# One block of 128 table rows in every three steps fetched row by row by SyncE in place of a GpSimd gather

## What was changed

The 31 looped steps of each layer run in ten groups of three and one step behind them, on all engines. In the last tile of each group GpSimd issues three gathers in place of four. The fourth block, 128 rows for the last 128 nodes, goes to a buffer of its own, `row_wise`: SyncE reads 16 indices at a time from HBM into registers and issues one 2 KB DMA for each row, once TensorE has freed the buffer. ScalarE and VectorE have the same loop in groups (not shown).

```diff
@@ shared
+        GROUP = 3
+        NGROUPS = (DEG - 1) // GROUP
+        REGS = 16
+
+        def in_groups(eng, step):
+
+            with eng.Fori(0, NGROUPS) as g:
+                for s in range(GROUP):
+                    step(g * GROUP + (s + 1), g, s)
+            for t in range(NGROUPS * GROUP + 1, DEG):
+                step(t, NGROUPS, t - 1 - NGROUPS * GROUP)
@@ SyncE
+            regs = [sp.alloc_register(f"row{i}") for i in range(REGS)]
+            src_block = src.rearrange("(b p t) -> b p t", p=P, t=DEG)[NBLK - 1]
+
+            def rows_one_by_one(layer, g):
+
+                sp.wait_ge(rows_free, g * (GROUP * NT) + (layer * LOOPED + ROWSLOTS))
+                sp.sem_inc(row_wise_turn, 1)
+                for k in range(P // REGS):
+                    with nc.allow_non_contiguous_dma("one index of each of 16 nodes"):
+                        sp.load(regs, src_block[k * REGS:(k + 1) * REGS, bass.ds(g * GROUP + GROUP, 1)])
+                    for i in range(REGS):
+                        p = k * REGS + i
+                        row = sp.snap(regs[i], min_val=0, max_val=N - 1)
+                        sp.dma_start(row_wise[p:p + 1, :], table[layer][bass.ds(row, 1), :]
+                                     ).then_inc(row_wise_landed[layer], 16)
...
+                for k in range(ROWSLOTS):
+                    sp.wait_ge(table_stored[k], 2 * 16 * (layer + 1) * NT // ROWSLOTS)
+                with sp.Fori(0, NGROUPS) as g:
+                    rows_one_by_one(layer, g)
@@ GpSimd
-            def gather_step(layer, t):
+            def gather_step(layer, t, place):
...
-                    for b in range(BPT):
+                    for b in range(BPT - 1 if place == GROUP - 1 and j == NT - 1 else BPT):
...
-                with pool.Fori(1, DEG) as t:
-                    gather_step(layer, t)
+                in_groups(pool, lambda t, group, place: gather_step(layer, t, place))
@@ TensorE
-            def gates_step(layer, t):
+            def gates_step(layer, t, group, place):
...
+                    by_one = place == GROUP - 1 and j == NT - 1
...
-                            last = nc.tensor.matmul(ps[:, bank + q, blk(b)], rows[:, slot, b, blk(q)], ident[:, :],
+                            row_block = row_wise[:, blk(q)] if by_one and b == BPT - 1 else rows[:, slot, b, blk(q)]
+                            last = nc.tensor.matmul(ps[:, bank + q, blk(b)], row_block, ident[:, :],
...
-                    pe.wait_ge(gathered[slot], (16 * BPT) * (layer * LOOPED // ROWSLOTS
-                                                            + (t - 1) * (NT // ROWSLOTS) + j // ROWSLOTS + 1))
+                    short = 1 if slot == ROWSLOTS - 1 else 0
+                    pe.wait_ge(gathered[slot], group * (16 * (BPT * NT // ROWSLOTS * GROUP - short))
+                               + 16 * (BPT * (layer * LOOPED // ROWSLOTS + place * (NT // ROWSLOTS) + j // ROWSLOTS + 1)
+                                       - short * layer * NGROUPS - (1 if by_one else 0)))
+                    if by_one:
+                        pe.wait_ge(row_wise_landed[layer], (group + 1) * (16 * P))
```

More of the change, by code:

```diff
@@ L67, in sage_lstm_resnorm_kernel @@
         rows = sb("rows", [P, ROWSLOTS, BPT, GW])
+        row_wise = sb("row_wise", [P, GW])
         cg = sb("cg", [P, NT + 2, TILE])
@@ L120, in sage_lstm_resnorm_kernel @@
         gather_turn = sem("gather_turn")
+        row_wise_turn = sem("row_wise_turn")
+        row_wise_landed = [sem(f"row_wise_landed{k}") for k in range(LAYERS)]
         rows_free = sem("rows_free")
@@ L398, in all_steps @@
                 first_step(layer)
-                with pe.Fori(1, DEG) as t:
-                    gates_step(layer, t)
+                in_groups(pe, lambda t, group, place: gates_step(layer, t, group, place))
             def h1_by_rows(j):
@@ L533, in all_steps @@
                 act_first(layer)
-                with act.Fori(1, DEG) as t:
-                    act_step(layer, t)
+                in_groups(act, lambda t, group, place: act_step(layer, t))
             all_steps(0)
@@ L654, in all_steps @@
                 state_first(layer)
-                with dve.Fori(1, DEG) as t:
-                    state_step(layer, t)
+                in_groups(dve, lambda t, group, place: state_step(layer, t))
                 h_split((layer + 1) * TILES - 1, NT - 1)
```

## What the kernel has to compute

```python
def _lstm_last(seq, wih, whh, bih, bhh):
    def step(carry, x_t):
        h, c = carry
        g = x_t @ wih.T + h @ whh.T + b
        i, f, gg, o = jnp.split(g, 4, axis=-1)
        c = sigmoid(f) * c + sigmoid(i) * tanh(gg)
        h = sigmoid(o) * tanh(c)
        return ((h, c), None)
    (h, _), _ = jax.lax.scan(step, (h0, h0), seq)
    return h

def _sage_conv(x, src, ...):
    msgs = x[src].reshape(n, d, c)
    aggr = _lstm_last(jnp.swapaxes(msgs, 0, 1), wih, whh, bih, bhh)
    return aggr @ wl.T + bl + x @ wr.T

h = relu(_sage_conv(x, src, ...conv1))
out = _sage_conv(h, src, ...conv2)
return _layernorm(x + out)
```

## The kernel as it stood

| | |
|---|---|
| median time of 3 runs | 2653.77 us (2653.66 to 2654.69) |
| profiled execution, its span | 2650.9 us |
| GpSimd (POOL) busy | 1946.8 us, 73% |
| TensorE (PE) busy | 2383.6 us, 90% |
| VectorE (DVE) busy | 2133.2 us, 80% |
| ScalarE (ACT) busy | 1482.0 us, 56% |
| HBM traffic over the span | 208 GB/s |

### One profiled run, no edit

One profiled execution on the slowest core, in us unless ns is written; L12 is line 12 of the kernel. 1 busy time (PEld: TensorE's weight loads), 2 busy tenths in 40 slices (PEclk: granted clock), 3 DMA queues, 4 the chain that ended last, 5 costly groups with the idle time before them and its releaser, 6 DMA issues.

```text
span 2650.9 us, 42486 instructions
## 1 busy us (share of the span) xinstructions
PE 2383.6 (90%) x14612; PEld 1543.6 (58%) x14612; DVE 2133.2 (80%) x3751; ACT 1482.0 (56%) x2139; POOL 1946.8 (73%) x2062
## 2 busy tenths in 40 slices
PE   7999999999999999999889999999999999999996
PEld 3655555555555555555545555555555555555554
DVE  6988888888888888888788888888888888888887
ACT  3655555555555555555545555555555555555555
POOL 6677777777777777777467777777777777777774
PEclk9999999999999999999999999999999999999998
DMA  8677777777777777777577777777777777777774
GB/s 271 190 210 210 210 210 210 210 210 209 210 210 210 209 210 210 210 210 210 153 232 210 210 210 210 210 210 210 210 210 210 210 209 210 210 210 210 210 210 119
DMA packets 191953, 550.66 MB, mean 208 GB/s; under 512 B 40256, under 2 KB 55232, under 8 KB 191936
## 3 DMA queue, kind: packets, MB, share of 16 engines
q0 software_dynamic: 160768, 524.42, 68.8%
q1 hardware_dynamic: 30352, 25.24, 3.0%
q10 hardware_dynamic: 816, 0.79, 0.1%
HBM read 529.34 MB, written 20.97 MB: 208 GB/s over the span
## 4 chain that ended last, share of the span: by engine, by line
POOL 58%; issue 35%; PE 3%; DMA 2%; DVE 1%; ACT 1%; POOLq 1%; SPq 0%; ACTq 0%; DVEq 0%
POOL rows L280 56%; POOL cg L264 2%; PE ps L342 1%; DMA rows<-table,stage 1%; PE ps L377 1%; DMA idx<-in_src 0%; DVE stage L649 0%; POOLq L274 0%; POOLq L296 0%; PE ps L437 0%; DVE stats L720 0%; PE ps L441 0%; DMA cg<-in_x,idx 0%; DVE h_hi L612 0%; DVE x_in L716 0%
## 5 line engine op out<-in xcount | busy, mean ns | idle before, releaser
L280 POOL DMA_INDIRECT rows<-table,stage x1984 | 1875.4, 945 | 615.9 <-issue 607.0
L377 PE MATMUL ps<-ident,rows 128*128 128x128 f32 x7936 | 1216.3, 276 | 221.1 <-DMA rows<-table,stage 215.3
L377 PEld LDWEIGHTS ps<-ident,rows 128*128 128x128 f32 x7936 | 953.0, 141 | 747.2 <-issue 428.3
L522 ACT ACTIVATE ps<-ps 128x1024 f32<-128x1024 f32 x496 | 500.0, 1008 | 551.2 <-PE ps L342 551.2
L342 PE MATMUL ps<-h_hi,w_hi 128*128 128x512 f16 x2032 | 771.0, 379 | 7.8 <-DVE h_lo L614 6.6
L342 PE MATMUL ps<-h_hi,w_lo 128*128 128x512 f16 x2032 | 770.9, 379 | 0.0
L342 PE MATMUL ps<-h_lo,w_hi 128*128 128x512 f16 x2032 | 770.8, 379 | 0.0
L640 DVE TENSOR_TENSOR fc<-ps,cg 128x512 f32<-128x512 f32 x496 | 342.8, 691 | 404.6 <-ACT ps L522 404.5
L492 ACT ACTIVATE tanc<-cg 128x512 f32<-128x512 f32 x512 | 323.0, 631 | 245.3 <-DVE cg L647 243.2
L528 ACT ACTIVATE ps<-ps 128x512 f32<-128x512 f32 x496 | 288.7, 582 | 248.0 <-PE ps L342 248.0
L647 DVE TENSOR_TENSOR cg<-ps,fc 128x512 f32<-128x512 f32 x496 | 343.2, 692 | 51.6
(11 more groups left out here) (73 smaller groups left out, 403.9 us busy)
## 6 DMA issues: line engine op xcount, KB each, us to landing
rows<-table,stage POOLq DMA_INDIRECT x1984, 3.7
table<-rows SPq DMA_DIRECT2D x32, 512.0 KB, 6.8
x_in<-in_x SPq DMA_DIRECT2D x8, 256.0 KB, 5.1
h_rows<-h_out SPq DMA_DIRECT2D x8, 256.0 KB, 2.3
out<-x_in SPq DMA_DIRECT2D x8, 256.0 KB, 2.3
cg<-in_x,idx POOLq DMA_INDIRECT x32, 6.1
w_in<-in_L_gnn_conv_whh SPq DMA_DIRECT2D x2, 256.0 KB
cg<-h_rows,idx POOLq DMA_INDIRECT x32, 2.7
```

The lines of the kernel that those rows point to most:

```text
L280: nc.gpsimd.indirect_dma_start(rows[:, slot, b, :], None, table[layer], bass.IndirectOffsetOnAxis(stage[:, j, b:b + 1].bitcast(u32), 0)).t ...
L377: last = nc.tensor.matmul(ps[:, bank + q, blk(b)], rows[:, slot, b, blk(q)], ident[:, :], start=b == 0, stop=False, is_transpose=True, ski ...
L522: nc.scalar.activation(ps[:, bank:bank + 2, :], ps[:, bank:bank + 2, :], ACT.Sigmoid, scale=1.0 / Z_SCALE).then_inc(fi_ready, 1)
```

## Timing with the edit

The edit cost 14.3% of the run time.

The kernel became slower: 3032.49 us median (3029.7 to 3037.74, 4 runs) against 2653.79 us (2653.66 to 2654.69, 4 runs), ratio 1.1428, 95% interval [1.1413, 1.1443]. That is 379 us more, in 20 groups 18.9 us each.

The account below looks back on a forecast made before the run. GpSimd's row gathers were taken to bound both loops. One gather fewer in each of 20 groups, 20 x 1.25 = 25 us, with SyncE's added work fitting, gave 2653.8 - 25 = 2629 us, range 2620 to 2700.

Parts of the forecast that it names:

- What bounds the kernel: Both loops: GpSimd's row gathers bound them, 1.25 us each; one fewer per group saves 25 us, added loop work stays hidden.
- The ending chain: Kernel before: the chain that ended last is 91% POOL and its issue gaps together.
- The time that SyncE has: SyncE's block in each group: about 119 us, less some 5 us for the tile, so 114 us.
- The one-row transfers: SyncE's 128 row issues a block: about 0.48 us each, 61 us, with about 0.2 us a row left for address arithmetic.
- The strongest way to the slower side: SyncE's issues: 0.3 us more each, block 125 us, TensorE waits in all 20 groups of about 130 us, end near 2850.
- The register load: SyncE's eight loads a block: 3.1 us each, estimated from the 64 KB index transfer's landing, 25 us together.
- the prediction's own sum: SyncE's block: 61 us of issues and 25 us of loads, 86 us of 114; expected to fit with little room.
- The range: Whole kernel: 2620 to 2700 us, around a likeliest 2629 us.
- the slower outcomes: Whole kernel slower than before: chance 0.30, against 0.64 for faster and 0.06 for the same.
- the full saving: Whole kernel: one gather fewer in each of 20 groups, 25 us, giving 2629 us as the likeliest time.

## Review

### Why the prediction was wrong

The main cause: filling 16 registers of SyncE with indices that lie 128 bytes apart in HBM takes 8.47 us, with the load of the tensor's address 9.8 us. SyncE fetches a block of 128 rows once in a group of three steps, and eight such loads are 78.5 of the 133.4 us that a block takes it. About 112 us are there, so TensorE waits for SyncE's rows in 19 of the 20 groups. With the loads taken out of the groups, and all 2,560 one-row transfers and the regrouped loops kept, the kernel took 2628.6 us instead of 3032.5 us, against 2653.2 us before.

- **What bounds the kernel: right.** GpSimd's gathers were put at 1.25 us each, all on the path, with everything else hidden. Without the loads the kernel fell by 24.6 us for 20 gathers, 1.23 us each (25 was forecast); with groups of four steps, which take 14 gathers from GpSimd, it fell by 17.0 us, 1.21 us each. (The ending chain was said to be 91% GpSimd and issue gaps; the page's two shares add up to 93%, and nothing hangs on it.)
- **The time that SyncE has: right.** About 114 us a block was given (119 less 5 for TensorE's tile). Three steps with one gather less take 118.75 us; the trace shows 5.3 us for the tile and 1.3 us for the last row's landing, which leaves 112. Groups of four steps, one block in 160 us, ended every wait of TensorE for the block of some 133 us, though its loads stayed as slow (8.41 us).
- **The one-row transfers: cheaper than feared.** They were put at 0.48 us each from issues of large transfers, with up to 0.2 us more for address arithmetic. Issue and arithmetic together took 0.43 us (0.225 us the issue), 54.9 us in the block of 133.4. The strongest way to the slower side was said to be dear issues, a block of 125 us and groups of 130 us. The issues were cheap; what was foreseen behind them, TensorE waiting in group after group, came from the loads, and with turns of 141 us.
- **The register load: here it failed.** The eight loads of a block were put at 3.1 us each, 25 us together, from the landing of a 64 KB transfer. But these loads hardly show among the transfers of the DMA engines (195,598 packets with 160 loads, 195,589 with two); SyncE itself stands still for them. A load measured 1.35 us for the tensor's address and 8.47 us for the indices, and eight took 78.5 us, three times the estimate. Put into the prediction's own sum, 78.5 + 54.9 = 133.4 against 112 us, it gives an overrun of 21 us a group.
- **The size follows from it.** A turn of SyncE, 133.4 + 1.3 + 5.3 us and small gaps, is 140.2 us in the one looked at; three steps with one gather less are 118.75 us. The matmuls that read SyncE's rows, with their first and last start, give all turns of a layer: the changed kernel in layers 0 and 1, then the kernel with the loads taken out in layers 0 and 1.

```profile
L414 PE MATMUL ps<-ident,row_wise x40: 272/420/421, 189.2 to 1463.4; 128*128 128x128 f32 x40
L414 PE MATMUL ps<-ident,row_wise x40: 272/352/421, 1683.6 to 2959.7; 128*128 128x128 f32 x40
...
L414 PE MATMUL ps<-ident,row_wise x40: 272/273/273, 182.6 to 1254.6; 128*128 128x128 f32 x40
L414 PE MATMUL ps<-ident,row_wise x40: 272/273/273, 1481.2 to 2553.3; 128*128 128x128 f32 x40
```

  Nine turns took 1274.2 and 1276.1 us in place of 1072.0 and 1072.1: 406 us more in 18 turns, 22.6 each. The first block of layer 0, which starts ahead of the loop, was 6.6 us late, and 7.5 us were won back between the layers and at the end. That is the whole difference of the two profiled executions, 3032.3 - 2627.0 = 405 us.
- **The range was wrong too.** It ended at 2700 us although the sum left 28 us of room beside an estimate for the loads that no row supported. Once the block is late, the kernel loses the overrun in each of 18 turns: by an estimate, four microseconds of it (72 us, against 25 saved) already lead past 2700. So most of the slower outcomes, which were given a chance of 0.30, lay outside the range.

What makes the load dear is not its count. With eight registers in place of 16 a load took 4.14 us, so the strided cost goes by the register, 0.52 to 0.53 us. But 16 neighbouring indices that start at a multiple of 64 bytes took 2.25 us, and with all loads of that kind the kernel reached a ratio of 0.9904 to the kernel before, the full saving. (Such a load names the rows of the wrong nodes, so this tells only the time.) Neighbouring indices from other starts took about 8 us, those from a multiple of 16 bytes about 2.1 us. Strided indices were slow from any start: the fastest of the 160 loads of the changed kernel took 6.4 us, though two groups in ten of each layer start at a multiple of 16 bytes; in one of them, the eighth of layer 0, the median load took 8.47 us. Why SyncE reads so was not measured.

The Trainium skill, in Runtime: NRT & Kernel Launch, section Instruction fetch mechanics, puts such a load at about 200 ns for each register even in bulk. That it goes by the register, the strided loads bear out; the size they do not, 530 ns here, nor do the 16 neighbouring indices in 2.25 us, 140 ns each. An estimate by the page, 3.2 us for 16, would have led to the same wrong forecast as the 3.1 us that was used. DMA: Bandwidth & Descriptors of the Trainium skill, section Latency and other measured facts, gives a tensor load a floor of about 600 ns; the trace agrees, the shortest address load of the changed kernel took 854 ns.

### What to carry to other kernels

When an idle engine takes over a share of the work, add up its whole serial turn, with the wait for its buffer and the reader's time in it, and compare it with the period it must keep: below the period it costs nothing, above it every microsecond is paid once a turn. Here one block in four steps in place of three turned a loss of 379 us into a saving of 17. Price each new kind of instruction by a row of its own kind, and if there is none, let the range hold the case that it is several times dearer. Indices that a sequencer loads into registers should, by these runs, lie together and aligned in HBM in the order in which they are used; in this kernel that would need a copy of `src` in another order, whose cost was not measured.

### What the runs showed of the hardware

- Filling 16 registers took 8.47 us strided, about 8 us from neighbouring words at a start that is no multiple of 16 bytes, and 2.1 to 2.25 us from neighbouring words at a multiple of 16 or 64 bytes.
- The last load of a turn was often shorter, 6.47 us at 1161.71 us against a median of 8.47 us. It ran while TensorE stood still and no gather was issued (DMA share 0.13 in place of 0.72). What lighter traffic has to do with it was not tested.
- Each load in the source brought a load of the tensor's address with it, 1.3 us a time, though the address never changes in the loop.
- A one-row transfer with a row number from a register kept SyncE for 0.43 us, and 2,560 of them left the gathers of GpSimd as they were, 0.946 us each against 0.945.
- In 19.9 us of a group in which TensorE stood idle its granted clock was 0.50, the 1.2 GHz level, and it stayed low at first when work came back. The timeline of the changed kernel around the end of a wait:

```profile
1036.80 0.63 PE L376 MATMUL ps<-h_hi,w_hi 128*128 128x512 f16 x1
...
1040.19 0.38 PE L376 MATMUL ps<-h_hi,w_hi 128*128 128x512 f16 x1
```

  Two stretches of the same turn (start:end and length, busy us of PE, PEld, DVE, ACT and POOL, then the granted clock, DMA share and GB/s):

```profile
1036.00:1040.00 4.00, 4.00 (x17) 2.70 (x18) 0.00 (x0) 0.05 (x1) 0.00 (x0) 0.59 0.00 2
1042.00:1100.00 58.00, 57.06 (x367) 39.41 (x366) 53.00 (x93) 37.23 (x53) 43.70 (x47) 1.00 0.72 204
```

  The same product took 0.63 us in the first tile after the wait and 0.38 us three microseconds later. That first tile holds `row_wise`, so its slowness lies on SyncE's turn; it is a part of the 5.3 us, about 1 us at most beside the 4.55 us a tile of the kernel before.
